# A lead of five steps instead of four for the edge groups of the last layer in a graph-network kernel

**Profile.** One profiled execution on the slowest core, in us unless ns is written; L12 is line 12 of the kernel. 1 busy time (PEld: TensorE's weight loads), 2 busy tenths in 40 slices (PEclk: granted clock), 3 DMA queues, 4 the chain that ended last, 5 costly groups with the idle time before them and its releaser, 6 DMA issues.

```text
span 1508.8 us, 36498 instructions
## 1 busy us (share of the span) xinstructions
PE 1225.4 (81%) x6476; PEld 873.0 (58%) x6476; DVE 1001.8 (66%) x4006; ACT 728.5 (48%) x1674; POOL 838.2 (56%) x1154
## 2 busy tenths in 40 slices
PE   0799999999389988888378777777499999899893
PEld 0588888777278766666255545555245555455453
DVE  3566665555645654544299987888249999877876
ACT  0244443222035442222178876777327777656665
POOL 5776665550377775550677665650566666555510
PEclk9999999999799999999699999999589999978985
DMA  3699999999478889999599999999246666777875
GB/s 71 182 312 304 303 302 327 342 352 344 168 226 278 272 264 327 370 364 337 177 305 343 329 339 324 378 363 325 73 118 203 207 208 205 222 223 243 262 221 172
DMA packets 293061, 403.05 MB, mean 267 GB/s; under 512 B 43478, under 2 KB 202839, under 8 KB 292970
## 3 DMA queue, kind: packets, MB, share of 16 engines
q10 hardware_dynamic: 87120, 266.66, 48.1%
q1 hardware_dynamic: 180538, 83.67, 20.6%
q0 software_dynamic: 25312, 51.78, 12.6%
HBM read 222.77 MB, written 179.16 MB: 266 GB/s over the span
## 4 chain that ended last, share of the span: by engine, by line
PE 25%; DMA 20%; issue 14%; SPq 12%; DVE 10%; ACT 7%; POOL 4%; ACTq 3%; DVEq 1%; POOLq 0%
SPq L542 6%; PE ps_node L1266 6%; PE ps_node L1257 5%; DMA win<-edge_rows 5%; PE ps_pair L1289 5%; DMA feat_t<-spill 4%; POOL gather_ring L643 3%; DVE ln_stats L1003 3%; DMA win<-plain_rows 3%; SPq L534 3%; DMA edge_rows<-edge_out 3%; PE ps_pair L1234 3%; ACT rows L1476 3%; ACT kept L1476 3%; SPq L545 2%
## 5 line engine op out<-in xcount | busy, mean ns | idle before, releaser
L643 POOL DMA_INDIRECT gather_ring<-h,src_ring x588 | 567.5, 965 | 249.2 <-issue 147.0
L1266 PEld LDWEIGHTS ps_node<-place,win 128*128 128x128 f32 x1764 | 287.0, 195 | 228.0 <-issue 184.5
L1266 PE MATMUL ps_node<-place,win 128*128 128x171 f32 (+1 forms) x1764 | 316.9, 316 | 66.1 <-DMA win<-plain_rows 60.4
L1422 ACT ACTIVATE next_t<-ps_node,rel_bt 128x512 f32<-128x512 f32 x294 | 200.1, 681 | 259.4 <-PE ps_node L1266 226.6
L945 DVE TENSOR_SCALAR place<-iota_row,window_node,window_weight 128x171 f32<-128x171 f32 (+1 forms) x882 | 282.5, 376 | 0.4
L984 DVE COPY rows<-ps_pair 128x512 f32<-128x512 f32 x196 | 135.3, 690 | 190.1 <-PE ps_pair L1289 184.5
L1257 PE MATMUL ps_node<-feat_t,root_w 128*128 128x512 f32 x380 | 205.0, 622 | 60.0 <-DMA feat_t<-spill 52.3
L1476 ACT ACTIVATE rows<-resid,ln_shift,ln_rstd 128x128 f32<-128x128 f32 x576 | 235.8, 481 | 21.0 <-issue 20.2
L643 POOL DMA_INDIRECT gather_ring<-in_x,src_ring x196 | 187.7, 958 | 71.7 <-issue 54.8
L1289 PE MATMUL ps_pair<-rel_w,next_t 128*128 128x128 f32 x1568 | 208.2, 276 | 3.2 <-ACT next_t L1422 3.2
L1289 PEld LDWEIGHTS ps_pair<-rel_w,next_t 128*128 128x128 f32 x1568 | 197.7, 192 | 4.4 <-ACT next_t L1422 2.2
(11 more groups left out here) (115 smaller groups left out, 1161.6 us busy)
## 6 DMA issues: line engine op xcount, KB each, us to landing
h<-rows ACTq DMA_DIRECT2D x121, 512.0 KB
win<-plain_rows SPq DMA_DIRECT2D x588, 64.0 KB
edge_rows<-edge_out ACTq DMA_DIRECT2D x98, 264.0 KB
feat_t<-in_x_t ACTq DMA_DIRECT2D x49, 512.0 KB
plain_rows<-gather_ring ACTq DMA_DIRECT2D x98, 256.0 KB
resid<-in_x ACTq DMA_DIRECT2D x49, 512.0 KB
out_x<-rows ACTq DMA_DIRECT2D x49, 512.0 KB
spill<-next_t ACTq DMA_DIRECT2D x46, 512.0 KB
```

The source lines that it names most:

```text
L643: pool.indirect_dma_start(out=gather_ring[:, k.slot(4), j, 0:D], out_offset=None, in_=h_tabs[l][:, :], in_offset=bass.IndirectOffsetOnAxis ...
L1266: op = pe.matmul(bank[:, lo:hi], rows_j[:, 0:D], place_j, start=False, stop=(j == kind.count - 1))
L1422: act.activation(next_t[:, g.slot(4), :], ps_node[b][:, :], func, bias=rel_bt[:, l:l + 1]).then_inc(s_next, 1)
```

**Old kernel.**

| what | value |
|---|---|
| median of 3 runs | 1504.5 us (1500.51 to 1518.97) |
| profiled execution, its own time | 1510.6 us |
| its span, first to last instruction | 1508.8 us |
| busy in the span: TensorE / VectorE / ScalarE / GpSimd | 81% / 66% / 48% / 56% |
| mean granted clock of TensorE, of full speed | 0.930 |
| DMA over the span | 267 GB/s |

**Reference program.**

```python
def conv(h, i):
    msg = h[src] * edge_weight[:, None]
    agg = jax.ops.segment_sum(msg, dst, num_segments=N)
    return agg @ W_rel[i] + b_rel[i] + h @ W_root[i]
...
x = _layernorm(x + _L0_gnn_ref(...), axis=-1)       # three conv, relu between
# last layer, _L1_gnn_ref
for g in range(3):
    mask = (group == g)[:, None]
    msg = msg + mask * (src_feat @ W[g] + b[g])
out = jax.ops.segment_sum(msg, dst, num_segments=x.shape[0])
return jax.nn.relu(out / jnp.maximum(deg, 1.0)[:, None])
...
x = _layernorm(x + _L1_gnn_ref(...), axis=-1)
```

**Change tried.** In the last layer alone the lead becomes five; the other layers keep four. A helper gives the lead of a layer, and the loops ahead of step 0 and the steps of VectorE, TensorE and ScalarE use it:

```diff
-GATHER_LEAD = LEAD + 3
+GATHER_LEAD = LEAD + 4
...
+def lead(l):
+
+    return LEAD + 1 if l == LAYERS else LEAD
...
-                    for k in range(0 if passes_edges(l) else LEAD):
+                    for k in range(0 if passes_edges(l) else lead(l)):
...
-                        k = m.plus(LEAD)
+                        k = m.plus(lead(l))
...
-                    for k in range(LEAD if edges_here else 0):
+                    for k in range(lead(l) if edges_here else 0):
...
-                                edge_transposes(l, m.plus(LEAD + 1))
+                                edge_transposes(l, m.plus(lead(l) + 1))
...
-                                edge_products(l, m.plus(LEAD), tiles)
+                                edge_products(l, m.plus(lead(l)), tiles)
...
-                    for k in range(LEAD):
+                    for k in range(lead(l)):
...
-                                    write_edges(l, m.plus(LEAD))
+                                    write_edges(l, m.plus(lead(l)))
...
-                                scale_rows(l, m.plus(LEAD if b else LEAD - 1), 1 - b)
+                                scale_rows(l, m.plus(lead(l) if b else lead(l) - 1), 1 - b)
...
-                                    write_edges(l, m.plus(LEAD - 1))
+                                    write_edges(l, m.plus(lead(l) - 1))
```

More of the change, by code:

```diff
@@ L1532, in step @@
                                 if l < LAYERS:
-                                    write_edges(l, m.plus(LEAD))
+                                    write_edges(l, m.plus(lead(l)))
                                 if not passes_edges(l):
-                                    edge_copy(l, m.plus(LEAD + 1))
+                                    edge_copy(l, m.plus(lead(l) + 1))
                             normalise(l, g.plus(-4))
                             if not (isinstance(m.n, int) and m.n == 0 and b == 0):
-                                scale_rows(l, m.plus(LEAD if b else LEAD - 1), 1 - b)
+                                scale_rows(l, m.plus(lead(l) if b else lead(l) - 1), 1 - b)
                             if b and l >= LAYERS - 1:
```

**Forecast.** After step 26 a loop of edge write, window read and TensorE products was taken to bound the kernel. Entry +4.9, second stretch -15.1 and exit -5.0 gave -15.2 us; between profile and median, 1492 us, range 1480 to 1507.

**Effect.** The kernel now needs 1.3% less time.

The changed kernel takes 1484.86 us (median; 1475.69 to 1485.23), the kernel before in the same measurement 1502.51: a ratio of 0.9868, 95% interval 0.9822 to 0.9914. So it is faster by some 20 us (13 to 27), within 2% of the time before. The forecast was 1492 us, between 1480 and 1507.

A forecast was written before the change was run, and what follows sets the result against it.

The forecast's parts named there:

- What bounds the second stretch: Steps 26 to 44, residual read from DRAM: a loop of 23.70 us carries three groups, 7.90 us each.
- What is late next: VectorE: Steps 26 to 44 at a lead of five: VectorE's 7.46 us a step sets the pace, the loop needing 5.9.
- The size of the second stretch, -15.1 us: Steps 26 to 44: 134.2 + 4.0 + 4.0 = 142.2 us, 15.1 less; ends 23.1 less and no gain.
- The mark of the prediction: Stretches timed by TensorE's node products: steps 4, 26, 44 and 48 begin at 1142.31, 1306.36, 1463.71 and 1491.74.
- The 4.0 us for denser traffic: Steps 26 to 44: fuller DMA engines make some windows late, 0.22 us a step for 18 steps.
- The switch: Step 26, two residual reads issued together: the wait and TensorE's clock fall cost 2.0 to 6.7 us, 4.0 taken.
- The entry, +4.9 us: Ahead of step 0: one more edge group on TensorE starts it 4.9 us later; ends 2.8 and 8.8.
- the sign of being right: At the entry: step 0 starts 4 to 6 us later after the layer's first gather.
- The exit, -5.0 us: Steps 44 to 48: window waits of 4.8 us and four copies go; 5.0 taken, ends 0 and 6.8.
- The sum and the median: Whole kernel: -15.2 us, 1495.4 from the profile's 1510.6; 1489 or 1495 from the median 1504.5, middle 1492.
- The rival with the whole gain: Whole kernel: clock holds through the switch, DMA engines keep up, -23.0 us, about 1484; chance 0.14.
- the estimate of 24 us lost: Steps 26 to 44, kernel before: mean clock 0.85 means 0.30 of 157.3 us at the lower level.

The follow-up runs named there:

- hold: Changed kernel, lead of five kept, but SyncE reads each step's windows one edge group later than needed: 1515.51 us, ratio 1.0021 to the kernel before.
- lead3: Lead of three in the last layer, where the kernel before has four and the changed one five: 1737.21 us (one execution).
- noread: Kernel before (lead of four) without the residual reads of steps 26 to 48, old data added instead: 1496.37 us against 1511.01, ratio 0.9883.
- before_early: Kernel before (lead of four) with the first residual read, step 26's, issued by ScalarE one step earlier: ratio 0.9961 to the kernel before.
- one_copy: Changed kernel without the second predicated copy of each half group, so the third edge type's product is left out: 1459.19 us (one execution).
- early_read: Changed kernel (lead of five) with the first residual read, step 26's, issued by ScalarE one step earlier: ratio 0.9889 to the kernel before.
- write_first: Kernel before (lead of four), but ScalarE scales and writes the edge group ahead of its half step's four normalisations: ratio 1.0078 to the kernel before.

**Why the prediction was right, and where it was off.**

- *What bounds the second stretch.* Right that a round of write, read and next write sets the step, and that more lead takes it away: hold gives the old stretch back by that wait alone, lead3 shows a round in the first stretch too, and noread shows that it binds at four only beside the residual reads. The path of the round was read from one stretch of the chain and is only half the case. The prediction had it go through the node and edge products of TensorE, three groups in 23.70 us, 7.90 each. With the clock up (before_early) and with a lead of three it goes through VectorE's offsets and copies, and carries a group less: two in 15.46 to 15.76 us, 7.7 to 7.9 each. That both come to nearly the same per group is luck, and so the forecast didn't suffer: at a lead of five either is under VectorE's step, 5.9 us by the one and 15.76 / 3 = 5.3 by the other. At three, where they differ, the expectation from the first (10.5 to 12 us a step) missed the 12.56.
- *What is late next: VectorE.* Right: with two of its copies fewer a step, the step of the second stretch falls from 7.29 to 6.70 us (one_copy).
- *The size of the second stretch, -15.1 us.* The mark of the prediction, the node products, gives -20.2. Two of its terms were mis-sized. The 4.0 us for denser traffic measured nothing: the DMA engines went to 0.85 and 0.90 and no window was late, since SyncE now issues most of the reads as soon as their slots come free (7.1 us of waits for slots, 4.0 for edge writes); steps 31 to 44 take 7.29 us, even under the 7.46 of the first stretch. The switch, for which I took 4.0 between 2.0 and 6.7, measured 5.7; I had argued that a wait of 2.03 us is shorter than the 3.02 behind which the clock fell. But the two are one event: TensorE's 3.02 us in the kernel before held VectorE's 2.03 for the read and 0.93 for a window behind it. The window wait went as forecast, the wait for the read grew to 3.24, TensorE stood 3.32 us, and the clock fell. Why the pair of reads took 6.83 us in place of 5.63 is not shown; in the other traces where the two are issued together that wait is between 1.9 and 4.1. The rest lies in the kernel before: its 154.7 us by the offsets scatters down to 148.7, and the mean of its two traces, 151.7, to 137.0, the mean of the two of the changed kernel, is -14.7.
- *The entry, +4.9 us.* Right in size, though the first pair of traces shows the opposite sign, 41.8 us before and 39.0 after where 4 to 6 us more had been named as the sign of being right. What scatters there is the moment at which TensorE's clock rises, which the last section shows. Among traces whose clock rose alike, the table gives 33.9 us at a lead of four and 39.0 at five (upper level after some 3.4 us), 37.9 and 42.7 (after 12.4), 41.8 and 41.9 against 46.7 twice (after 21.1): 4.8 to 5.1 us for one edge group, and 47.5 at a lead of six, another 4.8 (after 12.4). The prediction took the price from rows at the upper level and named the lower as the end of its range; it did not see that the same code gets either, at any lead.
- *The exit, -5.0 us.* Measured -4.1 on the node products of the two profiles; by the table's mark 31.2 to 24.4, and 28.7 to 23.5 in the second traces.
- *The sum and the median.* -15.2 us became -12.5 by taking the middle between profile and median. The profile gave -25.3, the medians -17.65, the ratio -20. So the range held and the middle, 1492, lies 7 us above the median. The rival with the whole gain, 1484, named the time; in mechanism it was only half right, since the clock did not hold through the switch. And of the profile's 25.3 us the 5.0 up to step 4 are the clock's at the entry and not the change's.
- *The two rules weighed in the prediction.* The DMA engines had room for the earlier reads: their share went to 0.90 in early_read with no late window, and to 0.97 in one_copy with two, 2.1 us in all. The Trainium skill's rule that the issuing engines share the same 16 DMA engines ("DMA: Bandwidth & Descriptors", section "Issuing engines are not separate DMA queues") speaks against the change only where these are full, and here they were not. On the clock, the stretch has 0.96 with the wait of 3.24 us in it, and 1.00 where that wait is taken away (early_read). That agrees with the Trainium skill, "TensorE: Matmul & The Clock Gate", section "HAM oscillation — how this bites in real kernels"; the estimate of 24 us lost by its count was too much, since the switch and all clock falls together are the 5 to 11 us above at a lead of four.

**What to carry to other kernels.**

When each step's reads wait for a write that a few steps before depends on the same engines, look for the round: its length divided by the groups that it carries is the least time of a step. There can be several rounds, each with its own number of groups; take them from the chain in more than one place, and count the groups by the writes on it. One more group of lead divides every one of them by more, while making one part shorter need not shorten the round, as write_first shows. Test it by holding the reads back by one group with the new lead kept; if the gain goes, it was the round. Where medians scatter by 1% because of stages that the change doesn't touch, compare the stage in several traces before trusting the sign of a few us.

**What was not expected of the hardware.**

TensorE's clock at the entry of the layer. Both kernels pause there, then gather and multiply the same edge groups. Timelines of the kernel before and of the changed one, first gather and some edge products (L1234, L1239):

```profile
1070.51 0.97 POOL L643 DMA_INDIRECT gather_ring<-h,src_ring  x1 [0.73 <-POOL src_ring L630]
...
1082.98 1.49 PE L1234 MATMUL ps_pair<-typed_w,edge_t 128*128 128x384 f32 x2
...
1104.11 0.91 PE L1234 MATMUL ps_pair<-typed_w,edge_t 128*128 128x384 f32 x2
```

```profile
1075.00 0.96 POOL L648 DMA_INDIRECT gather_ring<-h,src_ring  x1 [0.73 <-POOL src_ring L635]
...
1087.45 1.48 PE L1239 MATMUL ps_pair<-typed_w,edge_t 128*128 128x384 f32 x2
...
1090.75 0.91 PE L1239 MATMUL ps_pair<-typed_w,edge_t 128*128 128x384 f32 x2
```

In the changed kernel the products of the lower level (1.48 us a pair) give way to those of the upper (0.91) 3.3 us after the first; in the kernel before it took 21.1 us, with TensorE at work all the time between. That is where the -5.0 us from the first gather to step 4 in the two profiles come from: they outweigh the added edge group, and owe nothing to the change, since the table has a rise after some 3.4, 12.4 and 21.1 us both at a lead of four and at five. Why it comes at one or another is not shown.

The DMA engines carried 278 GB/s at a share of 0.90 in the second stretch of early_read without one late window, and 302 GB/s at 0.97 in one_copy with two waits for windows, 2.1 us together, where the same transfers at 0.76 went with 12 waits, 14.3 us, in the kernel before (VectorE, 1306.4 to 1463.7):

```profile
DVE rel_dst L920 <- DMA win<-edge_rows: 14.3, 12, 2.8
```

In these runs it counted when the reads were issued, not how full the engines were.
